# Attention loop of a gated two-layer block: P's copy after the step's small operations, weighted values ahead of the transposes

**Profile.** The page is one execution under the profiler, slowest core; times in us unless marked ns, Lnnn a source line. Parts: engine busy times, 40 slices in busy tenths (PEclk is TensorE's granted clock), DMA queues, the critical chain, the costliest instruction groups (busy, mean ns, idle before and its releaser), DMA issues.

```text
span 1225.4 us, 20776 instructions
## 1 busy us (share of the span) xinstructions
PE 863.7 (70%) x6830; PEld 566.2 (46%) x6831; DVE 746.6 (61%) x1274; ACT 451.9 (37%) x994; POOL 607.8 (50%) x680
## 2 busy tenths in 40 slices
PE   4166745988998537777778787861951999999860
PEld 2145533556654224444545454541531666666430
DVE  4747764445547756777778878858330555555563
ACT  3233321333322136555656666640310333332210
POOL 1099653766326867777765555520775000000676
PEclk8678956989999656766677768665985999999985
DMA  9922101345422110110000000000223333332343
GB/s 343 346 81 69 54 1 44 119 148 164 128 91 87 55 33 25 36 34 14 4 1 2 1 1 2 1 2 0 102 100 108 95 120 112 110 120 95 104 125 116
DMA packets 74795, 97.78 MB, mean 80 GB/s; under 512 B 7303, under 2 KB 65611, under 8 KB 74719
## 3 DMA queue, kind: packets, MB, share of 16 engines
q1 hardware_dynamic: 63807, 66.38, 17.0%
q0 software_dynamic: 10912, 30.41, 7.9%
HBM read 50.63 MB, written 46.14 MB: 79 GB/s over the span
## 4 chain that ended last, share of the span: by engine, by line
PE 32%; POOL 23%; issue 15%; DVE 13%; POOLq 7%; ACT 5%; DMA 4%; SPq 1%; DVEq 1%; ACTq 0%
PE PS L240 20%; POOL expert_in L473 5%; POOL sb_wa L485 4%; POOL sb_wk L1271 3%; PE PS L886 2%; PE PS L532 2%; DMA sb_wa<-expert_in 2%; POOLq L1217 2%; DVE sb_xnT L1024 2%; POOL sb_stg L1216 2%; POOLq L1139 2%; DVE sb_x_sb L631 2%; PE PS L561 2%; ACT sb_wk L964 1%; POOL sb_region L1218 1%
## 5 line engine op out<-in xcount | busy, mean ns | idle before, releaser
L485 POOL DMA_INDIRECT sb_wa<-expert_out,sb_slotu x96 | 95.2, 992 | 265.7 <-DMA expert_out<-sb_wa 230.1
L240 PE MATMUL PS<-sb_region,sb_wkh 88*128 (+1 forms) x1440 | 210.4, 296 | 16.3 <-issue 12.5
L240 PEld LDWEIGHTS PS<-sb_region,sb_wkh 88*128 88x128 f16 (+1 forms) x1440 | 135.4, 98 | 74.0 <-issue 31.9
L1024 DVE TENSOR_REDUCE sb_xnT<-PS 128x2 f32<-128x1024 f32 x128 | 155.9, 1218 | 6.6 <-PE PS L875 2.5
L240 PE MATMUL PS<-sb_xnT,sb_sgu 128*128 128x512 f16 x528 | 129.8, 399 | 18.4 <-DVEq L190 16.9
L473 POOL DMA_INDIRECT expert_in<-sb_xnf,sb_slotu x96 | 94.2, 982 | 86.8 <-DVEq L445 58.2
L964 ACT ACTIVATE sb_wk<-PS,sb_xnT 128x512 f32<-128x512 f32 x128 | 87.3, 694 | 58.8 <-DVE sb_xnT L1024 58.8
L1029 DVE TENSOR_SCALAR sb_wkh<-PS 128x1024 f16<-128x1024 f16 x112 | 76.9, 687 | 41.2 <-PE PS L898 40.6
L517 PE MATMUL PS<-sb_sdn,sb_wkh 128*128 128x256 f16 (+1 forms) x576 | 74.0, 280 | 31.0 <-DVE sb_wkh L646 24.2
L875 PE MATMUL PS<-sb_xnf 64*128 64x512 f16 x256 | 80.4, 502 | 14.5 <-ACT sb_wk L964 6.0
L240 PEld LDWEIGHTS PS<-sb_xnT,sb_sgu 128*128 128x128 f16 x528 | 53.2, 102 | 79.3 <-DVEq L190 17.0
(11 more groups left out here) (237 smaller groups left out, 1776.0 us busy)
## 6 DMA issues: line engine op xcount, KB each, us to landing
sb_wa<-expert_in SPq DMA_DIRECT2D x60, 256.0 KB, 2.8
expert_out<-sb_wa SPq DMA_DIRECT2D x60, 256.0 KB, 2.2
expert_in<-sb_zero SPq DMA_DIRECT2D x1, 10240.0 KB, 48.6
expert_in<-sb_zero SPq DMA_DIRECT2D x1, 5120.0 KB, 19.1
sb_stg<-gu POOLq DMA_DIRECT2D x13, 352.0 KB, 3.6
sb_stg<-gu SPq DMA_DIRECT2D x11, 352.0 KB, 3.0
sb_stg<-dn SPq DMA_DIRECT2D x21, 176.0 KB
sb_stg<-sgu SPq DMA_DIRECT2D x8, 352.0 KB, 21.9
```

The costliest lines, as they stand in the source:

```text
L240: last = nc.tensor.matmul(out_, lhs(i, c), rhs(j, c), start=(c == 0 and n == 0 and not begun), stop=(c == C - 1 and n == 2 and not more))
L485: nc.gpsimd.indirect_dma_start(xg[:, r * TOPK[l] + k, :], None, ys[l][:, :], bass.IndirectOffsetOnAxis(ap=slotu[:, k, t:t + 1], axis=0))\
L1024: nc.vector.tensor_reduce(h_nb[u], PS[:, 2 * u:2 * u + 2, :], AX, ALU.max, negate=True).then_inc(h_max, 1)
```

**Starting point.**

- median of 3 runs: 1227.45 us (1225.16 to 1231.49)
- profiled execution: 1227.17 us, span 1225.4 us
- granted TensorE clock, mean: 0.79
- TensorE busy: 863.7 us (70%)
- VectorE busy: 746.6 us (61%)
- GpSimd busy: 607.8 us (50%)
- ScalarE busy: 451.9 us (37%)

**Computes.**

```python
q = _fq_sym(q, axis=-1); k = _fq_sym(k, axis=-1); v = _fq_sym(v, axis=2)
attn = jnp.einsum('bhqd,bhkd->bhqk', q, k)
attn = jax.nn.softmax(attn.astype(jnp.float32), axis=-1)
attn = _fq_unsigned(attn, axis=-1)          # round(255 p / max p)
out = jnp.einsum('bhqk,bhkd->bhqd', attn, v)
out = jnp.transpose(out, (0, 2, 1, 3)).reshape(B, N, C)
return out @ Wp + bp
```

**Modification.** On TensorE the weighted values come before the transposes of the step, and one pair later. The copies of P come one pair later on both engines; on VectorE they and the normalisation stand ahead of the step's maximum, and the normalisation is in step 4 of the tile and not in step 3.

```diff
@@ attn1_pe
                 if s + 1 < NQ:
                     logits(s + 1)
+                if 4 <= s < NQ + 4:
+                    weighted(s - 4)
                 if 1 <= s < NQ + 1:
                     values(s - 1)
-                if 3 <= s < NQ + 3:
-                    weighted(s - 3)
@@ attn1_act
                 if s < NQ:
                     exponentials(s)
-                if 2 <= s < NQ + 2 and (s - 2) % PAIRS in ON_ACT:
-                    copies(s - 2)
+                if 3 <= s < NQ + 3 and (s - 3) % PAIRS in ON_ACT:
+                    copies(s - 3)
@@ attn1_dve
+                if pair == 4 and 1 <= t <= NT:
+                    normalised(t - 1)
+                if 3 <= s < NQ + 3 and (s - 3) % PAIRS not in ON_ACT:
+                    copies(s - 3)
                 if s < NQ:
                     maxima(s)
-                if 2 <= s < NQ + 2 and (s - 2) % PAIRS not in ON_ACT:
-                    copies(s - 2)
                 if pair == 0 and 2 <= t < NT + 2:
                     update(t - 2)
                 if pair == 1 and 2 <= t < NT + 2:
                     stats(t - 2)
-                if pair == 3 and 1 <= t <= NT:
-                    normalised(t - 1)
```

**Outcome.** The kernel now needs 0.83% more time.

The changed kernel takes 1237.08 us (median, 1231.4 to 1248.47) against 1228.79 us of the kernel before in the same measurement. The ratio is 1.0083, 95% interval 1.0056 to 1.011: slower by 0.8%, about 10 us. The medians themselves differ by 8.3 us; the ratio leaves out one execution of the kernel before, of 1283.52 us, which fell in a slower state of the chip. The profiled execution took 1235.95 us, with a span of 1234.0 us.

What follows compares the result with a forecast made beforehand. No engine was full; waits round a ring of TensorE, VectorE, ScalarE and GpSimd bound the loop. A loss of 0.9 us a tile against 0.3 to 0.9 gained netted about +0.3, +5 us over 16 tiles: 1232 us, range 1213 to 1249.

Steps and rivals of the forecast that it cites:

- a net loss of 5 us: Attention loop: about +0.3 us a tile over 16 tiles, nothing changed outside the loop; slower was given 0.42.
- The wait that the forecast named: VectorE's copy of pair s waits for weighted values of s-2, now behind the logits of s+3 on TensorE.
- the loss per tile: Between row maxima in the loop: +0.9 us a tile, set against the gain at the tile's edge.
- three steps of eight at bare pace: Maxima following each other at 1.9 us, maximum plus copy alone, would lose 0.2 to 0.4 us each.
- The floor of 4.2 us for two steps: Chain of exponentials, logits, weighted values, copy and next maximum: 2.1 us a step, over the bare 1.9.
- The gain at the tile's edge: Statistics and update on VectorE hide in the wait ahead of the copy, saving 0.3 to 0.9 us a tile.
- The rival: Steps so far above 2.1 us that the dependence never binds; 1208 us; faster was given 0.30.
- the new dependence: VectorE's copy, now between logits and their maxima, needs weighted values that TensorE issues behind those logits.
- the copy's 38.7 us of waiting: VectorE's idle time before the copy of P until the weighted values end; the rival gets half back.

**Why the prediction was right, and where its terms were off.**

The main cause: the copy of P now comes one pair later and stands straight ahead of the row maximum on VectorE, so that whatever holds the copy makes the maximum late. Moving the copies is enough: with nothing else changed in the kernel before, it took 1.0119 of its time (1.0054 to 1.0185). In the changed kernel the copy is held by a wait. It may overwrite its buffer only after weighted values that TensorE now issues behind the logits of the same maximum, and it waited for them 68 times, 48.1 us in the loop. With a third buffer, an edit that takes this wait away and leaves every list as it is, the kernel went from 1.0083 to 0.9977 of the kernel before, a gain of 1.06%, or 13 us. That is more than the whole loss.

- The sign and the size. Forecast were 1232 us and a net loss of 5 us. The measured loss is 0.83%, 10 us. The wait that the forecast named acts in the changed kernel, but it is not all of the cost (below). The range of 1213 to 1249 us held a gain as well as a loss, so a time inside it says little for the mechanism.
- The term that was mis-sized is the loss per tile. It was put at 0.9 us, as three steps of eight at bare pace that lose 0.2 to 0.4 us each. Three intervals between maxima did grow, by 0.65 (pair 2 to 3), 0.48 (7 to 0) and 0.41 us (5 to 6), 1.54 in sum. The net is 0.85 us a tile and was forecast at 0.3. That the time came out near 1232 us is in part luck: the loop lost 13.5 us in the two traces, and the rest of the program took 4.9 us less.
- The floor of 4.2 us for two steps was sound where nothing else stands in the way: from pair 6 to pair 0 of the next tile the two steps took 3.86 us before and 4.30 after. From pair 2 to 3 more stands between the old logits and the new ones (transposes of P and of the queries), and in the tile that was read the interval was 2.58 us. The growth from 5 to 6 was no step at bare pace (2.78 us before); it hangs on ScalarE's late copy, and fell to 2.91 us with that copy put back.
- The gain at the tile's edge was put at 0.3 to 0.9 us and measured 0.77 (4.59 to 3.82 us from pair 1 to 2). There the statistics run inside a wait, as forecast. The next interval gave 0.65 us of it back, and the third buffer did not change that one (2.39 and 2.35 us). So its growth is not shown to come from the wait for the weighted values.
- The rival was that the steps are too slow for the new dependence to bind, and that half of the copy's 38.7 us of waiting comes back. Over the whole loop the waiting grew from 40.6 to 48.1 us instead.
- What the forecast did not see: the copy's place costs time in a second way, without that dependence. With the copies alone moved the weighted values still stand ahead of these logits, the copies waited only 18.5 us for them, and the loss was the 1.0119 above. The update of x and the query scales wait for TensorE; the copy filled those waits and now stands behind them. With TensorE's order put back in the changed kernel, the time stayed at 1.0078, although the copies' waits fell to 20.1 us. With a third buffer and TensorE's new order, putting VectorE's copies back made no difference clear of noise (0.9961 and 0.994, overlapping intervals).
- How the two may fit. The weighted values ahead of the transposes may be a gain by themselves: TensorE's waits for GpSimd ahead of the transposes went from 67.5 us before to 48.5 after. The change would have taken this gain and lost it again to the copy's new wait. This is argued and not shown. The order with the third buffer is 0.9977 and the old order with two buffers 1.0078, other lists being equal, but that is two differences at once, and neither the old order nor the kernel before was run with a third buffer.
- ScalarE's copy, one pair later, goes with a wait of TensorE of 20.5 us; put back alone it changed nothing (1.0079). With the normalisation put back alone the kernel was slower still, at 1.015 (1.0088 to 1.0212), though not clearly beyond the changed kernel's 1.0083 (1.0056 to 1.011).
- TensorE's granted clock does not explain the loss: over the loop it was 0.69 before and 0.68 after, and the interval from 7 to 0 was 2.41 to 2.67 us in all tiles after, at granted clocks of 0.57 to 0.91, where 13 of 15 before took 2.06 or 2.07, at 0.59 to 0.77. It may be part of the third buffer's gain, where the clock over the loop was 0.74.

The Trainium skill says ("TensorE: Matmul & The Clock Gate", the section on the mechanism of packing small matmuls) that matmuls start and end strictly in program order. By that rule, a semaphore that counts the weighted values also stands for all that TensorE's list has ahead of them. The changed kernel's trace agrees in the step that was read: a copy at 691.82 us follows weighted values that start at 691.32, and these follow logits of 690.78, which their data do not need.

What stays open is the split of the 1.2% between the query scales, the update and ScalarE's copy, how the kernel before would do with a third buffer, and whether the copy's place costs anything in the new order.

**What to carry to other kernels.**

When an operation moves in one engine's list, look up what its buffer's release waits for, and where that releaser now stands in the other engine's list: with two buffers, one pair later on both sides made the copy of this kernel wait longer and not less (40.6 to 48.1 us). A long idle time ahead of an operation is not what moving it will save: if the idle time is TensorE's lateness, it moves to the next operation in the list, and whatever had filled it lands behind it. Put the operations that release the next stage (here the maximum) right behind what they wait for, and let those that nobody waits for soon (here the copy) stand ahead of the waits. With two buffers this was worth 1.2% here; with three, no difference clear of noise was measured.

**What the runs showed that was not expected.**

The granted TensorE clock differed between kernels of the same work. These rows are of the loop, from the first maximum's start to the last one's: window, its length, busy us of TensorE's matmuls and weight loads, VectorE, ScalarE and GpSimd, then the granted clock, the DMA share and GB/s. They are, in this order, of the kernel before, the changed kernel, the one with the third buffer alone, and the one with the third buffer and the copies in their old place:

```profile
454.01:800.19 346.18, 266.27 (x2640) 169.41 (x2639) 268.58 (x393) 217.04 (x567) 220.60 (x274) 0.69 0.04 11
451.30:811.02 359.72, 279.16 (x2647) 172.13 (x2646) 273.04 (x393) 219.35 (x565) 220.61 (x274) 0.68 0.04 10
460.14:807.43 347.29, 261.12 (x2636) 163.81 (x2635) 267.91 (x392) 217.62 (x565) 220.59 (x274) 0.74 0.04 11
452.72:792.78 340.06, 265.15 (x2636) 162.84 (x2635) 267.01 (x393) 218.76 (x567) 221.26 (x274) 0.75 0.04 11
```

Both kernels with a third buffer were granted more (the changed kernel with TensorE's order put back, with two buffers, had 0.72), and in the last one the whole loop was also the shortest. Part of their difference to the others may thus be clock and not order; no run here separates the two. Shorter stretches scatter more: from 700 to 800 us the clock was 0.69 before, 0.72 after and with the third buffer alone, and 0.80 in the last kernel.

```profile
700.00:800.00 100.00, 80.07 (x781) 49.20 (x779) 79.33 (x115) 61.62 (x162) 51.81 (x64) 0.72 0.01 1
```

This row is of the changed kernel. In the last kernel the same row reads:

```profile
700.00:800.00 100.00, 80.08 (x868) 50.17 (x864) 83.03 (x124) 66.47 (x173) 53.25 (x62) 0.80 0.01 1
```

TensorE is busy for the same 80 us in both, and the trace has 868 matmuls instead of 781. The two windows do not hold the same part of the work, so the counts can't be put down to the clock alone.
